# Another order of the steps of one unit in a software-pipelined attention loop, on four engines

## The chip, the cores and the metric

The kernel is written in Bass for one core of a Trainium2 chip. The metric is the device time of one execution in microseconds; 907.91 us is the median of three runs of the kernel before (907.8 to 908.02).

The engines are called as in the profile: PE is TensorE's matmuls, PEld its weight loads, DVE is VectorE, ACT is ScalarE, POOL is GpSimd, SP is SyncE. Each engine works through its own list of instructions in the order in which it is written; an instruction that must wait for a semaphore holds up everything behind it on its engine.

## The reference

Two layers over `x` (32 sequences of 64 tokens, 512 wide). The first mixes channels and adds a gated feed-forward network. The second is windowed attention over a paged cache of keys and values, followed by a mixture of eight experts, two for each token. The change touches the attention and the router beside it:

```python
q = _rope(_rms(q, q_norm_scale), pos); k = _rope(_rms(k, k_norm_scale), pos)
...
k_all = k_blocks[block_tables]...; v_all = v_blocks[block_tables]...
scores = jnp.einsum('bghtd,bgsd->bghts', qg, k_all) * SCALE
allowed = (kpos <= pos) & (kpos > pos - WINDOW)
scores = jnp.where(allowed, scores, -jnp.inf)
p = jax.nn.softmax(scores, axis=-1)
o = jnp.einsum('bghts,bgsd->bghtd', p, v_all)
x1 = o @ Wo.T
...
logits = jnp.clip(xt @ gate_w.T, -50.0, 50.0)
top_w, top_idx = jax.lax.top_k(logits, 2)
```

## The kernel before

The program has three stages: the first layer (to about 435 us in the profile), the attention (435 to 739 us), the experts (from 739 us). The change lies in the attention alone.

The attention goes over 64 **units**. Unit `n` is sequence `q = n // 2` and half of the heads `gp = n % 2`; it has two score tiles `s = 2n, 2n+1` of 128 x 320 (128 rows of queries, 320 keys: the window and the sequence's own 64). Four units, two sequences, are a **pair** `p = n // 4`, and `at = n % 4` is the place in the pair. These are the steps of a unit, with the engine and the line:

- `turn_k(n)`, PE L914: three transposes of the unit's keys, of 128, 128 and 64 rows, into a PSUM bank; `kT_copy(n)` on ACT, L1198, rounds them into `kT_hi`, and `kT_copy(n)` on DVE, L1775, subtracts and writes the rest `kT_lo`.
- `score(n)`, PE L935: six matmuls on 64 rows each, from `kT_hi`, `kT_lo` and the queries `qT_hi`, `qT_lo`. It waits for `kT_lo` of the same unit.
- `masked(s)`, DVE L1797, twice a unit: mask, row minimum and move to SBUF. It waits for the score.
- `exponential(s)`, ACT L1222, twice; then `normalize(s)`, DVE, twice: reciprocal L1802 and scaling L1804.
- `turn_p(s)`, PE L944, twice: three transposes of the probabilities; `pT_copy(s)`, ACT L1227.
- `values(n)`, PE L955: three products (two passes each) with the values, the last of them on 64 rows; `oT_copy(q)`, ACT L1243, once a sequence.

Once a pair come: `turn_q` (PE L921, ACT L1205, DVE `qT_copy` L1781); `project_o` (PE L972, eight passes of 128 x 512) and `y_copy` (ACT L1251); the router, which is `logits` (PE L965), `read_logits` (DVE L1817), `rank` (L1823 to L1828), `choose` (L1831 to L1837), `weigh` (L1843 to L1848) and `places` (PE L978, L979) with `place_entry` (DVE L1855 to L1859); and two pieces of the experts' weights, split by ACT (L1217) and DVE (L1876, or L1867 in the early pairs). DVE makes a mask (`make_mask`, L1788) every other unit. POOL gathers keys and values of each sequence from memory (L541, L549, L558) into one of four buffers, which comes free when `values` of an earlier sequence is done.

Each engine runs a loop over `n` written by hand, with the steps of different units in one turn: in turn `n` PE turns the probabilities of unit `n`, makes the values of `n-1`, the score of `n+2` and the keys of `n+3`, while DVE normalizes `n+1`, masks `n+2` and splits the keys of `n+3`. Nothing but this written order and the semaphores decides what runs when.

## Time and profile before

| what | value |
|---|---|
| median of three runs | 907.91 us |
| the profiled execution | 907.8 us, of which the span from first to last instruction is 906.2 us |
| PE busy in the span | 846.6 us (93%) |
| DVE busy | 657.1 us (73%) |
| ACT busy | 388.3 us (43%) |
| POOL busy | 416.9 us (46%) |
| granted TensorE clock, mean | 0.961 of full speed |
| the chain that ended last | PE 77%, DVE 10%, DMA 5%, issue 3% |

PE's busy time is modelled from pipelined matmuls, so a PE that shows as busy all the time may still have waited a little; its weight loads (PEld) and the steps of the chain show that better. DVE's next instruction may start some 0.1 us before the end of the last one, so costs on DVE are taken from start to start.

### The profile page before, as it was taken

How to read it: one execution, taken by the hardware profiler on the slowest of the kernel's cores; microseconds unless marked ns; L12 is line 12 of the kernel's file. 1: busy time of each engine (PE TensorE's matmuls, PEld its weight loads, DVE VectorE, ACT ScalarE, POOL GpSimd, SP SyncE). 2: the span in 40 equal slices, each digit the busy share in tenths (PEclk: the TensorE clock that was granted, in tenths of full speed). 3: DMA queues.
4: the chain of work that ended last, by engine and by line, in shares of the span. 5: the costliest groups of instructions: out<-in, count | busy, mean ns of one | idle time of the engine just before them, and what ended most of it. 6: DMA issues, size and time to landing. Idle time of an engine off the chain costs nothing.

```text
span 906.2 us, 14777 instructions
## 1 busy us (share of the span) xinstructions
PE 846.6 (93%) x4053; PEld 627.6 (69%) x4053; DVE 657.1 (73%) x1897; ACT 388.3 (43%) x869; POOL 416.9 (46%) x478
## 2 busy tenths in 40 slices
PE   7699999999999999999689999999999959999994
PEld 6688846775678657864567777777677727888883
DVE  5754679976898589959688999999998853444441
ACT  2522233223322332249366678878877711111110
POOL 3311334443434320000376667767776344667872
PEclk9589999999999999999599999999999988999997
DMA  9736354203230331044443434444443126743771
GB/s 246 266 115 216 139 209 167 49 1 94 71 76 1 93 92 43 1 135 165 137 121 103 119 100 132 142 135 141 120 135 95 32 56 199 211 137 82 139 116 23
DMA packets 66356, 105.40 MB, mean 116 GB/s; under 512 B 29811, under 2 KB 31107, under 8 KB 66158
## 3 DMA queue, kind: packets, MB, share of 16 engines
q0 software_dynamic: 30368, 50.69, 22.0%
q1 hardware_dynamic: 34974, 52.14, 17.8%
q10 hardware_dynamic: 944, 1.74, 0.8%
q8 instruction: 32, 0.52, 0.3%
q14 instruction: 38, 0.31, 0.1%
HBM read 91.63 MB, written 37.49 MB: 142 GB/s over the span
## 4 chain that ended last, share of the span: by engine, by line
PE 77%; DVE 10%; DMA 5%; issue 3%; ACT 2%; POOL 1%; SPq 1%; POOLq 0%; DVEq 0%; ACTq 0%
PE bank L821 15%; PE bank L1072 13%; PE bank L955 9%; PE bank L854 8%; PE bank L832 8%; PE bank L972 6%; PE bank L944 5%; PE bank L935 4%; PE bank L914 3%; DMA up_raw<-in_up_t 2%; PE bank L1062 2%; PE bank L965 2%; PE bank L800 1%; DVE rot_a L1673 1%; DVE rot_b L1674 1%
## 5 line engine op out<-in xcount | busy, mean ns | idle before, releaser
L558 POOL DMA_INDIRECT kv_t<-kv_dram,own_new x64 | 65.2, 1018 | 140.5 <-DMA kv_dram<-kv_out 112.2
L854 PE MATMUL bank<-wqkv,x1T 128*128 128x512 f32 x256 | 112.1, 593 | 1.4 <-ACT x1T L1136 1.4
L955 PE MATMUL bank<-pT,kv_t 128*128 128x256 f32 (+1 forms) x384 | 106.0, 396 | 0.0
L1124 ACT ACTIVATE silu<-bank,gs 128x512 f32<-128x512 f32 x44 | 30.4, 690 | 157.6 <-PE bank L821 157.5
L541 POOL DMA_INDIRECT kv_t<-in_kv_cache,own_cache x64 | 69.8, 1091 | 48.0 <-PE bank L955 19.6
L854 PEld LDWEIGHTS bank<-wqkv,x1T 128*128 128x128 f32 x256 | 47.7, 190 | 57.5 <-issue 57.5
L955 PEld LDWEIGHTS bank<-pT,kv_t 128*128 128x128 f32 (+1 forms) x384 | 62.5, 188 | 24.8 <-issue 21.6
L1301 ACT ACTIVATE zT_hi<-bank 128x512 fp32r<-128x512 f32 x44 | 26.4, 599 | 122.5 <-PE bank L1062 122.5
L1222 ACT ACTIVATE prob<-prob,mx 128x320 f32<-128x320 f32 x128 | 70.7, 557 | 13.3 <-DVE mx L1797 13.2
L832 PE MATMUL bank<-down_w,hdn_hi 128*128 128x512 f32 x176 | 69.3, 394 | 7.5 <-DVE hdn_lo L1573 7.5
L1072 PE MATMUL bank<-experts_hi,zT_hi 128*128 x176 | 73.6, 418 | 0.0
L821 PE MATMUL bank<-hT_hi,gate_w 128*128 128x512 f32 x176 | 70.9, 403 | 1.7 <-issue 1.7
L1072 PE MATMUL bank<-experts_hi,zT_lo 128*128 x176 | 69.8, 397 | 0.0
L821 PE MATMUL bank<-hT_lo,gate_w 128*128 128x512 f32 x176 | 69.5, 395 | 0.0
L1072 PE MATMUL bank<-experts_lo,zT_hi 128*128 x176 | 69.5, 395 | 0.0
L821 PE MATMUL bank<-hT_hi,up_w 128*128 128x512 f32 x176 | 69.0, 392 | 0.0
L821 PE MATMUL bank<-hT_lo,up_w 128*128 128x512 f32 x176 | 68.8, 391 | 0.0
L832 PE MATMUL bank<-down_w,hdn_lo 128*128 128x512 f32 x176 | 68.6, 390 | 0.0
L1797 DVE CUSTOM_DVE_ANT_0 prob<-bank,mask 128x320 f32<-128x320 f32 x128 | 57.7, 487 | 10.7 <-PE bank L935 7.2
L1568 DVE SCALAR_TENSOR_TENSOR hdn<-bank,us,silu 128x512 f32<-128x512 f32 x44 | 32.9, 748 | 42.5 <-ACT silu L1124 42.4
L2057 POOL DMA_INDIRECT table_dram<-slot_val,slot_idx x32 | 51.0, 1594 | 25.3 <-POOL slot_val L2054 25.3
L944 PE MATMUL bank<-ident,prob 128*128 128x128 f32 (+1 forms) x384 | 56.8, 281 | 1.4 <-DVE prob L1804 1.4
(338 smaller groups left out, 2083.8 us busy)
## 6 DMA issues: line engine op xcount, KB each, us to landing
table_dram<-wexp POOLq DMA_DIRECT2D x16, 512.0 KB, 2.9
xr<-in_x SPq DMA_DIRECT2D x4, 1024.0 KB, 6.2
yx_dram<-x SPq DMA_DIRECT2D x16, 256.0 KB, 2.2
q_dram<-q_out SPq DMA_DIRECT2D x16, 256.0 KB, 2.1
kv_dram<-kv_out SPq DMA_DIRECT2D x16, 256.0 KB, 2.3
early_stage<-table_dram SPq DMA_DIRECT2D x8, 512.0 KB, 7.9
q_t<-q_dram SPq DMA_DIRECT2D x16, 256.0 KB
stage<-table_dram SPq DMA_DIRECT2D x16, 256.0 KB, 4.1
```

The source lines that it names most:

```text
L541: pool.indirect_dma_start(kv_t[q % KVB][:, c, :], None, kv_cache, bass.IndirectOffsetOnAxis(own_cache[:, at:at + 1], 0), bounds_check=POOL ...
L558: pool.indirect_dma_start(kv_t[q % KVB][0:rows, c, :], None, kv_dram, bass.IndirectOffsetOnAxis(own_new[0:rows, at:at + 1], 0), bounds_che ...
L821: mm = pe.matmul(bk(2 * (i % 2) + half), w[:, k, i * P:(i + 1) * P], part[:, k, :].bitcast(form), start=(k == 0 and n == 0), stop=(k == KT ...
L832: mm = pe.matmul(bk(4 + j), part[:, i % 3, j * P:(j + 1) * P].bitcast(form), down_rows[:, i, :], start=(i == 0 and n == 0), stop=(i == IT ...
L854: mm = pe.matmul(bk(2 * (j % 2) + half), x1T[:, k, j * P:(j + 1) * P], wqkv[:, k, half * T:(half + 1) * T], start=(k == 0), stop=(k == KT ...
L944: mm = pe.transpose(bk(2 + s % 2)[0:rows, c * P:(c + 1) * P], prob[s % PROBS][:, c * P:c * P + rows], ident[:, :])
L955: mm = pe.matmul(bk(O_BANKS[q % 2])[:, gp * 2 * P:(gp + 1) * 2 * P], kv_t[q % KVB][0:rows, c, v:v + 2 * HD], pT[0:rows, n % 2, c, :, :].re ...
L972: mm = pe.matmul(bk(6), rows[:, k, :, :].rearrange("p b t -> p (b t)"), wo[:, k, :], start=(k == 0), stop=(k == KT - 1))
L1072: mm = pe.matmul(bk(4 + i % 2), y[:, i % 2, k, :], w[k][:, bass.ds(e, 1), :].rearrange("p a n -> p (a n)"), start=(k == 0 and n == 0), sto ...
L1222: act.activation(prob[s % PROBS][:, :], prob[s % PROBS][:, :], ACT.Exp, bias=mx[:, s % 8:s % 8 + 1], scale=-1.0, accum_out=rsum[:, s % 8:s ...
L1797: dve.tensor_tensor_reduce(prob[s % PROBS][:, :], bk(s % 2)[:, 0:KEYS], mask[:, s // 4 % 2, :], MASKED, MASKED, ALU.add, ALU.min, mx[:, s ...
L2057: pool.indirect_dma_start(table_dram, bass.IndirectOffsetOnAxis(slot_idx[:, 0:1], 0), slot_val[:, :], None, compute_op=ALU.add).then_inc(e ...
```

## The change

The change adds and removes no instruction. It writes the steps of a turn in another order on three engines, and changes two waits:

- **PE**: `score(n+2)` comes first in the turn, ahead of `turn_p`; `turn_k(n+3)` comes ahead of `values(n-1)`. In the third turn of a pair `project_o(p-1)` comes after `places` and `logits` in place of ahead of them, and its wait for `oT_ready` goes. `turn_k` runs through its three pieces in ascending order, so the 64-row piece is last.
- **DVE**: `masked(n+2)` and `qT_copy` come ahead of `normalize(n+1)`; `rank` comes right after `read_logits`.
- **ACT**: `qT_copy` comes ahead of `pT_copy`, and `kT_copy` ahead of the odd sequence's `oT_copy`. `oT_copy` waits for `y_ps` (the projection) where it waited for `lg_ps` (the logits).

```diff
-                    for c, rows in reversed(list(enumerate(KCH))):
+                    for c, rows in enumerate(KCH):
                         mm = pe.transpose(k_bank(n)[:, c * P:c * P + rows], kv_t[q % KVB][0:rows, c, gp * P:(gp + 1) * P], ident[0:rows, 0:rows])
...
                 for n in range(UNITS):
                     p, at = n // 4, n % 4
+                    if n + 2 < UNITS:
+                        score(n + 2)
                     turn_p(2 * n)
                     turn_p(2 * n + 1)
-                    if n >= 1:
-                        values(n - 1)
-                    if n + 2 < UNITS:
-                        score(n + 2)
                     if n + 3 < UNITS:
                         if at == 3 and p >= 1:
                             pe.wait_ge(lg_read, p)
                         turn_k(n + 3)
+                    if n >= 1:
+                        values(n - 1)
                     if at == 0 and p + 1 < PAIRS:
...
                     if at == 2 and p >= 1:
-                        if p + 1 < PAIRS:
-                            pe.wait_ge(qT_ready, 2 * p + 4)
-                            pe.wait_ge(oT_ready, 2 * p)
-                            project_o(p - 1)
                         pe.wait_ge(kT_ready, min(n + 4, UNITS))
                         if p >= 2:
                             places(p - 2)
                         logits(p - 1)
+                        if p + 1 < PAIRS:
+                            pe.wait_ge(qT_ready, 2 * p + 4)
+                            project_o(p - 1)
...
                 def oT_copy(q):
                     act.wait_ge(o_ps, q + 1)
                     if 2 <= q < B - 2:
-                        act.wait_ge(lg_ps, q // 2)
+                        act.wait_ge(y_ps, q // 2)
...
+                    if at == 1 and p + 1 < PAIRS:
+                        qT_copy(p + 1)
                     if at == 3:
                         oT_copy(2 * p)
                         if 1 <= p < PAIRS - 1:
                             y_copy(p - 1)
                     pT_copy(2 * n)
                     pT_copy(2 * n + 1)
+                    if n + 3 < UNITS:
+                        kT_copy(n + 3)
                     if at == 1 and p >= 1:
                         oT_copy(2 * p - 1)
-                    if at == 1 and p + 1 < PAIRS:
-                        qT_copy(p + 1)
-                    if n + 3 < UNITS:
-                        kT_copy(n + 3)
...
                         read_logits(p - 1)
-                    if n + 1 < UNITS:
-                        normalize(2 * n + 2)
-                        normalize(2 * n + 3)
-                    if at == 3 and p >= 1:
                         rank(p - 1)
                     if n + 2 < UNITS:
                         masked(2 * n + 4)
                         masked(2 * n + 5)
                     if at == 1 and p + 1 < PAIRS:
                         qT_copy(p + 1)
+                    if n + 1 < UNITS:
+                        normalize(2 * n + 2)
+                        normalize(2 * n + 3)
```

In the rows below, `kv_t` with a number is one of the four buffers of keys and values, `prob` with a number one of six probability tiles; `ISA ... <-bank0,mask` is `masked`, and the `ISA mx` row behind it reads its minimum. Line numbers of the kernel after are one lower on ACT and DVE.

On DVE, from the split of one unit's keys to that of the next (the second turn's end and the third turn of a pair), first before:

```order
L1775 TENSOR_TENSOR kT_lo_218<-bank2,kT_hi_191 128x320
L1802 RECIPROCAL rinv_204<-rsum_202 128x1
L1804 TENSOR_SCALAR prob4_223<-prob4_223,rinv_204 128x320
L1802 RECIPROCAL rinv_204<-rsum_202 128x1
L1804 TENSOR_SCALAR prob_5_192<-prob_5_192,rinv_204 128x320
L1797 ISA prob0_219,mx_201<-bank0,mask_188 128x320
L1797 ISA mx_201 128x1
L1797 ISA prob1_220,mx_201<-bank0,mask_188 128x320
L1797 ISA mx_201 128x1
L1775 TENSOR_TENSOR kT_lo_218<-bank2,kT_hi_191 128x320
```

and after the change:

```order
L1774 TENSOR_TENSOR kT_lo_218<-bank2,kT_hi_191 128x320
L1796 ISA prob0_219,mx_201<-bank0,mask_188 128x320
L1796 ISA mx_201 128x1
L1796 ISA prob1_220,mx_201<-bank0,mask_188 128x320
L1796 ISA mx_201 128x1
L1801 RECIPROCAL rinv_204<-rsum_202 128x1
L1803 TENSOR_SCALAR prob4_223<-prob4_223,rinv_204 128x320
L1801 RECIPROCAL rinv_204<-rsum_202 128x1
L1803 TENSOR_SCALAR prob_5_192<-prob_5_192,rinv_204 128x320
L1774 TENSOR_TENSOR kT_lo_218<-bank2,kT_hi_191 128x320
```

The two normalizations, which stood between the split of the keys and the mask, now stand behind the mask, and the mask follows the split of the keys with nothing between.

On PE, the second turn of a pair, before:

```order
L944 MATMUL bank1<-ident_49,prob0_219 128x128 x2
L944 MATMUL bank1<-ident_49,prob0_219 64x128
L944 MATMUL bank1<-ident_49,prob1_220 128x128 x2
L944 MATMUL bank1<-ident_49,prob1_220 64x128
L955 MATMUL bank2<-pT_224,kv_t10_214 128x256 x3
L935 MATMUL bank0<-kT_hi_191,qT_hi_216 128x320 x2
L935 MATMUL bank0<-kT_lo_218,qT_hi_216 128x320 x2
L935 MATMUL bank0<-kT_hi_191,qT_lo_217 128x320 x2
L914 MATMUL bank2<-ident_49,kv_t00_185 128x64
L914 MATMUL bank2<-ident_49,kv_t00_185 128x128 x2
```

and after:

```order
L935 MATMUL bank0<-kT_hi_191,qT_hi_216 128x320 x2
L935 MATMUL bank0<-kT_lo_218,qT_hi_216 128x320 x2
L935 MATMUL bank0<-kT_hi_191,qT_lo_217 128x320 x2
L944 MATMUL bank1<-ident_49,prob0_219 128x128 x2
L944 MATMUL bank1<-ident_49,prob0_219 64x128
L944 MATMUL bank1<-ident_49,prob1_220 128x128 x2
L944 MATMUL bank1<-ident_49,prob1_220 64x128
L914 MATMUL bank2<-ident_49,kv_t00_185 128x128 x2
L914 MATMUL bank2<-ident_49,kv_t00_185 128x64
L955 MATMUL bank2<-pT_224,kv_t10_214 128x256 x3
```

The three rows of the score moved from behind the values to the head of the turn, and the transposes of the keys from the end to ahead of the values.

On PE, the end of a pair's third turn, before:

```order
L955 MATMUL bank2<-pT_224,kv_t10_214 128x256 x3
L935 MATMUL bank0<-kT_hi_191,qT_hi_216 128x320 x2
L935 MATMUL bank0<-kT_lo_218,qT_hi_216 128x320 x2
L935 MATMUL bank0<-kT_hi_191,qT_lo_217 128x320 x2
L914 MATMUL bank2<-ident_49,kv_t00_185 128x64
L914 MATMUL bank2<-ident_49,kv_t00_185 128x128 x2
L972 MATMUL bank3<-wo_187,oT_189 128x512 x4
L978 MATMUL bank2<-ab_225,tri_194 128x16
L979 MATMUL bank2<-counts_226,ones_sq_195 128x16
L965 MATMUL bank2<-wr_57,oT_189 128x8 x4
```

and after, to the head of the fourth turn:

```order
L914 MATMUL bank2<-ident_49,kv_t00_185 128x128 x2
L914 MATMUL bank2<-ident_49,kv_t00_185 128x64
L955 MATMUL bank2<-pT_224,kv_t10_214 128x256 x3
L978 MATMUL bank2<-ab_225,tri_194 128x16
L979 MATMUL bank2<-counts_226,ones_sq_195 128x16
L965 MATMUL bank2<-wr_57,oT_189 128x8 x4
L972 MATMUL bank3<-wo_187,oT_189 128x512 x4
L935 MATMUL bank0<-kT_hi_191,qT_hi_216 128x320 x2
L935 MATMUL bank0<-kT_lo_218,qT_hi_216 128x320 x2
L935 MATMUL bank0<-kT_hi_191,qT_lo_217 128x320 x2
```

The projection (L972) went behind the places and the logits, and what follows it is the score of the fourth turn instead of that turn's transposes.

## Rows read from the trace of the kernel before

**Rows 1.** windows: busy time (x instructions) of each engine in a stretch, granted TensorE clock

```profile
435.00:739.00 304.00, 296.31 (x1738) 214.02 (x1737) 267.45 (x1056) 213.74 (x597) 193.82 (x188) 0.96 0.38 108
577.05:594.56 17.51, 17.51 (x108) 12.64 (x107) 16.41 (x66) 14.13 (x38) 12.29 (x13) 1.00 0.47 137
```

**Rows 2.** waits, 500 to 712 us: engine, waited for, us, times, longest

```profile
ACT oT L1243 <- PE bank L965: 22.4, 13, 3.0
...
PEld bank L944 <- DVE prob L1804: 5.0, 22, 0.5
DVE chosen L1855 <- PE bank L965: 4.0, 2, 2.0
```

**Rows 3.** timeline of DVE: start, us, engine, line, operation, tiles, [idle before]

```profile
580.76 0.75 DVE L1781 TENSOR_TENSOR qT_lo<-bank,qT_hi 128x256 fp32r<-128x256 f32 x2
581.43 0.48 DVE L1775 TENSOR_TENSOR kT_lo<-bank,kT_hi 128x320 fp32r<-128x320 f32 x1
581.83 0.15 DVE L1802 RECIPROCAL rinv<-rsum 128x1 f32<-128x1 f32 x1
...
582.95 0.48 DVE L1797 CUSTOM_DVE_ANT_0 prob<-bank,mask 128x320 f32<-128x320 f32 x1
...
583.77 0.48 DVE L1775 TENSOR_TENSOR kT_lo<-bank,kT_hi 128x320 fp32r<-128x320 f32 x1
584.17 0.54 DVE L1788 SCALAR_TENSOR_TENSOR mask<-jrow,thr,band 128x320 f32<-128x320 f32 x1
584.65 2.12 DVE L1876 TENSOR_TENSOR experts_lo<-stage,experts_hi 128x512 fp32r<-128x512 f32 x2
...
588.53 0.16 DVE L1817 TENSOR_SCALAR lg<-bank 128x8 f32<-128x8 f32 x1
...
589.74 0.15 DVE L1823 TENSOR_REDUCE rt<-lg 128x1 f32<-128x8 f32 x1
...
590.95 0.49 DVE L1797 CUSTOM_DVE_ANT_0 prob<-bank,mask 128x320 f32<-128x320 f32 x1 [0.21 <-DVE gtr L1828]
...
591.77 0.49 DVE L1775 TENSOR_TENSOR kT_lo<-bank,kT_hi 128x320 fp32r<-128x320 f32 x1
...
593.42 0.15 DVE L1802 RECIPROCAL rinv<-rsum 128x1 f32<-128x1 f32 x1
```

**Rows 4.** timeline of TensorE's weight loads, third unit of a pair

```profile
581.41 0.29 PEld L955 LDWEIGHTS bank<-pT,kv_t 64*128 64x128 f32 x2 [0.33 <-issue]
581.99 0.21 PEld L935 LDWEIGHTS bank<-kT_hi,qT_hi 64*128 64x128 f32 x2 [0.28 <-issue]
```

**Rows 5.** timeline of TensorE's matmuls, the same place

```profile
582.38 0.34 PE L935 MATMUL bank<-kT_hi,qT_lo 64*128 64x320 f32 x2
```

**Rows 6.** timeline where DVE waits for a score: matmul, then DVE

```profile
474.33 0.31 PE L935 MATMUL bank<-kT_hi,qT_lo 64*128 64x320 f32 x1
...
474.86 0.49 DVE L1797 CUSTOM_DVE_ANT_0 prob<-bank,mask 128x320 f32<-128x320 f32 x1 [0.68 <-PE bank L935]
```

**Rows 7.** chain of waits, 570 to 600 us: start, us, what

```profile
583.12 3.44 PE bank L972 x8
...
586.68 0.89 PE bank L965 x8
...
593.64 0.44 PE bank L921 x4
...
597.46 0.66 PE bank L944 x6
598.12 1.49 PE bank L955 x6
```

**Rows 8.** timeline of POOL's gathers for the keys and values

```profile
593.65 0.99 POOL L541 DMA_INDIRECT kv_t<-in_kv_cache,own_cache  x1 [1.42 <-PE bank L955]
...
608.75 0.99 POOL L558 DMA_INDIRECT kv_t<-kv_dram,own_new  x1 [0.75 <-issue]
```

**Rows 9.** waits of DVE, 442 to 482 us, the first six units

```profile
DVE prob L1797 <- PE bank L935: 5.8, 6, 2.5
```

## The prediction

> **What bounds the kernel now.** The change lies in one stage, so I first cut the span into stages. The attention takes 304 of 906.2 us [rows 1]. Within it a steady pair of four units takes 17.51 us, PE shows as busy all the time, and DVE for 16.41 us. The share alone does not say which of the two is the bound, so I looked at who waits. In 212 us DVE waits for another engine in only a handful of places (4.0 us in two waits for the logits is all that counts), while PE's weight loads wait 5.0 us in 22 places for probabilities that DVE has just scaled [rows 2]. DVE's timeline shows why: each instruction starts where the last one lets it, from one end of the pair to the other [rows 3]. The 1.1 us between busy time and period are the small steps of the router, each of which waits for its own engine's last result. So DVE is the bound, PE is some 0.4 us a pair behind it, and ACT is far off (14.13 of 17.51 us busy [rows 1]; it waits 22.4 us for PE before `oT_copy` [rows 2]). A saturated DVE has two consequences: nothing can make a pair shorter than DVE's work, and every wait put into DVE's list lengthens the pair in full.
>
> DVE's work by steps, from start to start [rows 3]: two masks 0.82 (582.95 to 583.77), `kT_copy` 0.40, two normalizations 1.12 (581.83 to 582.95; others are a little shorter, I take 1.1), `make_mask` 0.48, `qT_copy` 0.67 and about 0.1 ahead of it, expert pieces with `weigh` and `place_entry` 3.88 (584.65 to 588.53), `rank` with the gap behind it 1.21, `choose` 1.25 (591.77 to 593.42 less 0.40). Four units, two masks and the rest give 4 x 2.32 + 0.96 + 0.77 + 3.88 + 0.08 + 1.21 + 1.25 = 17.4, the 17.51 of the row.
>
> **The loop that the change closes.** Two dependences meet. `score(n+2)` needs `kT_lo` of unit n+2, the last thing that DVE does in turn n-1. `masked(n+2)` needs that score. Before, DVE's next step after `kT_lo` is a pair of normalizations, 1.1 us of work that needs nothing of PE, and the score is made under it. After the change the mask is the next step, and the normalizations stand behind it. Nothing covers the way to PE and back except what a turn happens to have between the two.
>
> The price of the way: `kT_lo` runs 0.48 us from 581.43 to 581.91 [rows 3], and the score's first weight load starts at 581.99, 0.08 later [rows 4]. The last matmul of that score starts at 582.38 and takes 0.34, so it ends at 582.72, 0.73 after the load [rows 5]. Where DVE really waited for a score, the matmul ended at 474.64 and the mask started at 474.86, 0.22 later [rows 6]. Sum: 0.48 + 0.08 + 0.73 + 0.22 = 1.51 us from the start of `kT_lo` to the start of the mask, against 0.40 if nothing is waited for.
>
> Now a pair turn by turn, each from its first mask to the next turn's. Within a turn DVE now does masks, (`qT_copy`), normalizations, `kT_lo`; the last starts 1.92 after the mask, or 2.69 in the second turn.
>
> - Second to third turn: nothing stands between `kT_lo` and the mask. 2.69 + 1.51 = 4.2 us, where the work is 3.1. DVE loses 1.1.
> - First to second turn: `make_mask` (0.48) stands between, so DVE could go on at 1.92 + 0.88 = 2.80. The loop would give 3.43, but PE is later still. Its turn is score 0.52, `turn_p` 0.66, `turn_k` 0.42, `values` 1.49, `turn_q` 0.44 ([rows 7]; the score and `turn_k` from the same stretch) and some 0.2 for changes of form (below), 3.73 in all. It started 1.08 before the mask, so the next score starts at 2.65 and the mask at 2.65 + 0.73 + 0.22 = 3.6. DVE loses 0.8.
> - Fourth to first turn: `choose` stands between, 1.92 + 1.65 = 3.57, and the score is there at about 3.4. No loss.
> - Third to fourth turn: DVE's work is 0.82 + 1.1 + 0.40 + 0.48 + 3.88, then `read_logits`, behind which `rank` must now wait for its result (0.22 in place of 0.08), and `rank` 1.21: 8.1. On PE, places, logits and projection (0.1 + 0.89 + 3.44 [rows 7]) start when `kT_lo` of n+3 is there, 2.5 after the mask, and end at 6.9; score and wait make 7.85. DVE still decides, by 0.25. Before, the projection covered the wait for `kT_lo`; that cover is gone, but `values` now stands in its place and ends at about the same time. `oT_copy` of the fourth turn waits for the projection in place of the logits; both were the last thing of PE's turn, so it starts as late as before, and the keys' rounding behind it is ready some 0.3 us before DVE wants it.
>
> Together 4.2 + 3.6 + 3.57 + 8.1 = 19.5 us a pair, **2.0 us more** than 17.51. What remains free: removing PE's waits for scaled probabilities (0.4 us a pair) gives nothing, as PE is not the bound; `turn_k` ahead of `values` brings the keys earlier to ACT and DVE, which then wait for nothing there, but DVE wants them only after its normalizations.
>
> How often: twelve pairs go at the full price, 24 us. The next has no expert pieces left, so PE's 7.85 decides, and I take 1.7. The last pair has no third mask: 0.7 and another 0.7 in the drain, where unit 63 is normalized later. In the first six units DVE waits 5.8 us for scores as it is [rows 9], held by the first gathers, and my walk through them ends 0.8 later. Sum 24 + 1.7 + 1.4 + 0.8 = 28 us. The profiled execution took 907.8 us (span 906.2), 0.1 from the median, so I forecast **936 us**.
>
> **Changes of form on PE.** Before, the 64-row steps stand together: the last chunk of `values`, the score, the first chunk of `turn_k`. After, the score is followed by 128-row transposes, and the 64-row chunk of `turn_k` stands between 128-row work. The row: a 64-row weight load behind 128-row ones comes 0.33 us late, of which about 0.1 shows as later starts [rows 4]. With two more changes a unit that is 0.2 us a unit, 0.8 a pair.
> The Trainium skill, TensorEngine Tiling (Array Packing), Key Properties, states that changing the tiling mode drains the array while using another tile of the same mode does not; the 0.33 us agrees. By that rule alone the whole price of the change would be on PE.
>
> **The rivals.**
>
> - *PE is the bound, and only the changes of form count.* PE's pair would be 17.51 - 0.4 + 0.8 = 17.9, 0.4 x 14 = 6 us more: 914. For it, PE shows 100% busy; against it, rows 2 and 3. Chance 0.04.
> - *The loop is shorter than I make it.* If the 0.22 of [rows 6] is mostly there where DVE's queue is empty, and the mask behind `make_mask` is covered, only about 1.1 us a pair is lost: 907.8 + 15 = 923. Range 917 to 928. Chance 0.12.
> - *A second queue falls in.* POOL needs 15.1 us from the first to the last gather of two sequences (593.65 to 608.75 [rows 8]), is released by `values`, and `values` now comes later in the turn and `turn_k` earlier. I find some 2 us of slack for it, and 0.3 for ACT behind the projection. If either is gone, or the changes of form hit PE where it leads, a pair takes 20.2 us or more: 0.7 x 14 = 10 more, 946. Range 943 to 955. Chance 0.11.
> - *PE falls to its lower clock.* The granted clock is 1.00 in a steady pair [rows 1]. With idle pieces of about 0.5 to 1 us in half of the turns it could fall, and PE's work of some 17 us a pair would double: well over 1000 us. Chance 0.02.
> - *Faster.* If DVE had slack under which the way to PE and back fits, its gaps would vanish, and the changes would pay: PE's waits (5.0 us) and DVE's for the logits (4.0 us) [rows 2] would go, 907.8 - 9 = 899. The logits do come 3.4 us earlier in the turn than behind the projection. This decides once DVE has over 2 us of slack a pair; the rows show none. Chance 0.02.
> - *The same.* The written order binds, as nothing reorders the lists, so the change does what it says; it would cost nothing only if gain and loss met by chance. Chance 0.02.
>
> **The numbers.** My own case, two bubbles of about 1 us a pair, takes 0.67 and spans 928 to 943. The range reaches from 923 to 946: it takes in half of the shorter loop and of the second queue. A difference under 0.2% (1.8 us) is about what a measurement of this kernel cannot tell from none. Faster 0.02, within 0.2% 0.02, slower 0.96.
>
> **What would show it.** In the profile after, DVE's masks should wait for PE's score (L935) some 26 times in the steady stretch, some 1.1 us before the third turn of a pair and 0.8 before the second, none elsewhere; DVE's busy time unchanged at 657 us; PE's loads for the score waiting for `kT_lo`; the period of a pair 19.5; first layer and experts unchanged. I am wrong in size if the wait is there at one place only, and wrong in kind if DVE has no waits and PE's period grew, or if the waits are for gathers.

## The result and the profile after

| | before | changed |
|---|---|---|
| median, same chip | 907.96 us (4 runs) | 944.06 us (4 runs, 943.89 to 945.83) |
| ratio | | 1.0394 (95% interval 1.0368 to 1.0419) |
| profiled execution, its span | 907.8, 906.2 us | 943.03, 941.5 us |
| PE, DVE busy | 846.6, 657.1 us | 874.3, 656.4 us |
| attention | 435 to 739 us | 435 to 775 us |
| a steady pair | 17.51 us | 19.78 us |

The change costs 36 us. The forecast was 936 us with a range of 923 to 946, so the time lies inside the range, 8 us above the likeliest value. It lies outside the 928 to 943 us that the prediction gave to its own mechanism, and inside the 943 to 955 us of one of its rivals.

The windows of the changed kernel answer to [rows 1]: the whole attention, then one steady pair, cut where the projection starts.

```profile
435.00:775.00 340.00, 325.65 (x1742) 215.72 (x1740) 266.92 (x1058) 210.57 (x597) 190.22 (x188) 0.96 0.34 97
604.10:623.88 19.78, 19.41 (x108) 12.75 (x108) 16.16 (x66) 13.90 (x40) 12.04 (x13) 1.00 0.42 122
```

DVE (third number of each line) does the same work, 266.92 us where it was 267.45. PE (first) has grown from 296.31 to 325.65 us, though it has the same instructions at the same clock. So two things happened at once: DVE got idle time, and PE's steps got longer. The waits from 500 to 740 us show the first:

```profile
POOL kv_t L541 <- PE bank L955: 46.7, 13, 5.1
ACT oT L1242 <- PE bank L972: 43.3, 12, 5.0
DVE prob L1796 <- PE bank L935: 33.7, 37, 2.2
PEld bank L935 <- issue: 21.1, 37, 1.1
...
PEld bank L978 <- DVE kT_lo L1774: 4.1, 12, 0.5
```

Where DVE waited 4.0 us for the logits [rows 2], it now waits 33.7 us in 37 places for a score, three a pair. The weight loads for the score are late in just as many places, which the profile puts down to "issue" and not to `kT_lo`; the row of the weight load further below shows that one of the three waits for `kT_lo` all the same. DVE's timeline of one pair shows where it waits. The number in brackets is the idle time ahead:

```profile
592.32 0.49 DVE L1796 CUSTOM_DVE_ANT_0 prob<-bank,mask 128x320 f32<-128x320 f32 x1
...
594.14 0.48 DVE L1774 TENSOR_TENSOR kT_lo<-bank,kT_hi 128x320 fp32r<-128x320 f32 x1
596.21 0.49 DVE L1796 CUSTOM_DVE_ANT_0 prob<-bank,mask 128x320 f32<-128x320 f32 x1 [1.12 <-PE bank L935]
...
598.69 0.48 DVE L1774 TENSOR_TENSOR kT_lo<-bank,kT_hi 128x320 fp32r<-128x320 f32 x1
600.20 0.49 DVE L1796 CUSTOM_DVE_ANT_0 prob<-bank,mask 128x320 f32<-128x320 f32 x1 [1.02 <-PE bank L935]
...
608.45 0.49 DVE L1796 CUSTOM_DVE_ANT_0 prob<-bank,mask 128x320 f32<-128x320 f32 x1 [0.54 <-PE bank L935]
...
612.09 0.49 DVE L1796 CUSTOM_DVE_ANT_0 prob<-bank,mask 128x320 f32<-128x320 f32 x1
```

Read the third turn first. `kT_lo` starts at 598.69, the mask that needs it through the score at 600.20: 1.51 us, the length of the loop that the prediction worked out. `kT_lo` ends at 599.17. The first weight load of this score starts 0.07 later:

```profile
599.24 0.22 PEld L935 LDWEIGHTS bank<-kT_hi,qT_hi 64*128 64x128 f32 x2 [0.74 <-issue]
```

Its last matmul ends at 599.98 (599.64 and 0.34), and the mask starts 0.22 after that. The other two late loads of a pair (595.28 and 607.57) follow `turn_q` and the projection, not `kT_lo`. From first mask to first mask the four turns take 3.89, 3.99, 8.25 and 3.64 us; the prediction had 3.6, 4.2, 8.1 and 3.57.

The chain of waits of the changed kernel shows the second thing, PE's longer steps, over the second and third turn:

```profile
591.85 0.81 PE bank L944 x6
592.66 0.42 PE bank L914 x3
593.08 1.69 PE bank L955 x6
594.77 0.59 PE bank L921 x4
595.35 0.64 PE bank L935 x6
...
598.90 0.37 issue
599.27 0.71 PE bank L935 x6
```

`turn_p` takes 0.81 us (0.66 in [rows 7]), `turn_q` 0.59 (0.44), `values` 1.69 (1.49). In a whole pair the chain leaves PE for one piece of 0.37 us. PE is thus nearly the bound of the changed kernel as well.

**How the 36 us are spread.** The first mask of a unit marks the same point of DVE's list in both kernels. For unit 0 it starts 1.26 us later after the change (448.33 and 447.07), for unit 12 it is 5.35 us (500.85 and 495.50). The next twelve pairs take 238.05 us in place of 210.24, 27.8 more, so that the mask of unit 60 starts 33.2 us later. The remaining 2.1 of the 35.3 us between the spans come after it.

### The profile page after: what moved, and what is told of

It is laid out like the page before. It is cut to its first block, busy times and chain, and to the rows that moved or that the text cites. A ratio compares the mean times of both kernels' runs of the same rounds, so it can differ in the third digit from the quotient of the medians.

```text
span 941.5 us, 14763 instructions
## 1 busy us (share of the span) xinstructions
PE 874.3 (93%) x4053; PEld 627.3 (67%) x4053; DVE 656.4 (70%) x1897; ACT 384.9 (41%) x869; POOL 418.0 (44%) x478
## 4 chain that ended last, share of the span: by engine, by line
PE 78%; DVE 10%; DMA 5%; issue 3%; ACT 2%; SPq 1%; POOL 1%; POOLq 0%; DVEq 0%; ACTq 0%
PE bank L821 14%; PE bank L1071 13%; PE bank L955 11%; PE bank L832 7%; PE bank L854 7%; PE bank L972 6%; PE bank L944 5%; PE bank L935 4%; PE bank L914 3%; PE bank L1061 2%; DMA up_raw<-in_up_t 2%; PE bank L965 2%; DVE rot_a L1672 1%; PE bank L800 1%; DMA kv_t<-in_kv_cache,own_cache 1%
## 5 line engine op out<-in xcount | busy, mean ns | idle before, releaser
L955 PE MATMUL bank<-pT,kv_t 128*128 128x256 f32 (+1 forms) x384 | 112.1, 412 | 0.0
L541 POOL DMA_INDIRECT kv_t<-in_kv_cache,own_cache x64 | 65.7, 1026 | 82.6 <-PE bank L955 53.8
L1226 ACT ACTIVATE pT<-bank 128x384 f32<-128x384 f32 x128 | 56.0, 492 | 30.7 <-PE bank L944 30.4
L2055 POOL DMA_INDIRECT table_dram<-slot_val,slot_idx x32 | 53.5, 1673 | 25.3 <-POOL slot_val L2052 25.3
```

The costliest lines, as they stand in the source:

```text
L541: pool.indirect_dma_start(kv_t[q % KVB][:, c, :], None, kv_cache, bass.IndirectOffsetOnAxis(own_cache[:, at:at + 1], 0), bounds_check=POOL ...
L955: mm = pe.matmul(bk(O_BANKS[q % 2])[:, gp * 2 * P:(gp + 1) * 2 * P], kv_t[q % KVB][0:rows, c, v:v + 2 * HD], pT[0:rows, n % 2, c, :, :].re ...
L1226: act.activation(pT[:, s // 2 % 2, :, s % 2, :], bk(2 + s % 2)[:, 0:NCH * P].rearrange("p (c t) -> p c t", c=NCH), ACT.Copy).then_inc(pT_r ...
L2055: pool.indirect_dma_start(table_dram, bass.IndirectOffsetOnAxis(slot_idx[:, 0:1], 0), slot_val[:, :], None, compute_op=ALU.add).then_inc(e ...
```

## The experiments

One table for all twelve. The period is the median distance of two `places` (the first weight load of L978) over the first twelve pairs of the profiled execution. "Changes" counts on paper how often in a pair PE goes from 64-row to 128-row steps or back. The kernel before, on the same chips, took 910.76 (e1 to e4), 910.06 (e5 to e8) and 909.82 us (e9 to e12).

| kernel | us | ratio, 95% interval | period | changes | clock, 500 to 700 us |
|---|---|---|---|---|---|
| before | 907.96 | 1 | 17.51 | 8 | 1.00 |
| changed | 944.06 | 1.0394 [1.0368, 1.0419] | 19.78 | 20 | 1.00 |
| e1 only DVE's order | 1005.64 | 1.1047 [1.1002, 1.1091] | 23.90 | 8 | 0.92 |
| e2 all but DVE's order | 933.35 | 1.0258 [1.0224, 1.0293] | 19.14 | 20 | 1.00 |
| e3 changed, 64-row steps grouped | 941.80 | 1.0350 [1.0303, 1.0397] | 19.21 | 12 | 0.99 |
| e4 before, only ascending pieces | 921.04 | 1.0129 [1.0095, 1.0163] | 18.21 | 16 | 1.00 |
| e5 e3 with DVE's order of before | 929.43 | 1.0228 [1.0192, 1.0264] | 18.64 | 12 | 1.00 |
| e6 before, joint reciprocal | 906.33 | 0.9960 [0.9947, 0.9974] | 17.19 | 8 | 1.00 |
| e7 changed, joint reciprocal | 943.12 | 1.0364 [1.0337, 1.0392] | 19.60 | 20 | 1.00 |
| e8 before, projection last | 943.02 | 1.0366 [1.0341, 1.0391] | 20.21 | 8 | 0.93 |
| e9 e5, keys first on ACT | 925.81 | 1.0178 [1.0161, 1.0195] | 18.17 | 12 | 1.00 |
| e10 e3, keys first on ACT | 937.32 | 1.0301 [1.0284, 1.0318] | 19.15 | 12 | 1.00 |
| e11 changed, projection back | 965.93 | 1.0622 [1.0600, 1.0645] | 21.27 | 20 | 0.93 |
| e12 e8 with filler | 924.36 | 1.0162 [1.0145, 1.0179] | 18.48 | 8 | 1.00 |

### e1: only DVE's order

```diff
-                    if n + 1 < UNITS:
-                        normalize(2 * n + 2)
-                        normalize(2 * n + 3)
...
                     if at == 1 and p + 1 < PAIRS:
                         qT_copy(p + 1)
+                    if n + 1 < UNITS:
+                        normalize(2 * n + 2)
+                        normalize(2 * n + 3)
```

(`rank` moves up with it, as in the change.)

> The kernel before with the new order on DVE alone; PE, ACT and their waits as before, so TensorE has no further changes of form. Theory A (the way from kT_lo to PE and back stands uncovered on DVE): DVE loses 1.1 us before a pair's third turn and about 0.6 before the second, rank 0.14; a pair takes 19.3 us, the kernel 932 to 935. Theory B (PE's own work grew by the changes of form and by lost overlap, and decides the changed kernel): PE is as before, so the kernel stays near 908 to 912.

1005.64 us, far outside of both. A longer loop had closed than the one I had walked through. The chain of waits, one turn (start, us, what):

```profile
591.08 0.40 DVE prob L1804
...
591.52 1.04 PE bank L944 x6
592.56 1.21 PE bank L955 x5
...
594.05 0.47 PE bank L935 x2
...
595.22 0.40 DVE prob L1797
...
595.74 0.40 DVE prob L1804
...
596.18 0.82 PE bank L944 x4
```

With PE's order of before, the score of unit n+2 stands behind `turn_p(n)` and `values`. With DVE's new order, the scaling of unit n+1 stands behind the mask of n+2, which needs that score. So scaling, `turn_p`, `values`, score, mask and scaling form one serial loop: 591.52 to 596.18, 4.66 us for a unit, with both engines idle in turn. A part of the time is the clock: it was 0.76 from 602 to 607 us in the same pair, behind a wait of PE of 1.9 us for a scaling. The new order of PE is thus the counterpart that DVE's order needs: with the score first, the loop is gone. The two halves of the change can't be judged one by one and added.

### e2: all of the change but DVE's order

```diff
-                        rank(p - 1)
-                    if n + 2 < UNITS:
-                        masked(2 * n + 4)
-                        masked(2 * n + 5)
-                    if at == 1 and p + 1 < PAIRS:
-                        qT_copy(p + 1)
                     if n + 1 < UNITS:
                         normalize(2 * n + 2)
                         normalize(2 * n + 3)
+                    if at == 3 and p >= 1:
+                        rank(p - 1)
+                    if n + 2 < UNITS:
+                        masked(2 * n + 4)
+                        masked(2 * n + 5)
+                    if at == 1 and p + 1 < PAIRS:
+                        qT_copy(p + 1)
```

> The changed kernel with DVE's order as before: the normalizations cover the way to PE again. Theory A: only the changes of form remain, which the prediction put at 0.8 us a pair of which 0.4 shows, 914. Theory B: in the changed kernel's chain a pair holds 19.4 us of PE's own steps and 0.37 of waiting, so 19.4 us a pair remain, 937 to 941.

933.35 us. The masks' waits for a score shrink from 27.1 to 2.2 us (500 to 700 us in both), and still the pair takes 19.14 us. The window from 500 to 700 us shows PE busy without a gap at full clock:

```profile
500.00:700.00 200.00, 200.00 (x1105) 133.93 (x1105) 173.51 (x682) 139.35 (x388) 132.98 (x124) 1.00 0.42 116
```

The chain consists of PE's steps alone, `turn_p` 0.80 to 0.81, `values` 1.69, `turn_q` 0.59. So PE's own work has risen to 19.1 us a pair. This is a floor under the changed kernel, and the prediction had it at 17.9.

### e3: the 64-row steps grouped again

```diff
                     if n + 2 < UNITS:
                         score(n + 2)
+                    if n + 3 < UNITS:
+                        if at == 3 and p >= 1:
+                            pe.wait_ge(lg_read, p)
+                        turn_k(n + 3)
                     turn_p(2 * n)
                     turn_p(2 * n + 1)
-                    if n + 3 < UNITS:
-                        if at == 3 and p >= 1:
-                            pe.wait_ge(lg_read, p)
-                        turn_k(n + 3)
```

(and `turn_k` starts with its 64-row piece, as before.)

> The changed kernel with turn_k moved right behind the score and its 64-row piece first again, so that the 64-row steps of a turn stand together; everything else of the change stays, DVE's order too. Theory A: the loop is untouched, 930 to 934. Theory B: PE gets back about 0.35 us a unit, 1.4 a pair, so if PE alone decided, a pair would take about 18.0 us and the kernel 915 to 920.

941.80 us, period 19.21: 0.57 less than the changed kernel, for eight changes of form fewer. PE is no longer full (190.44 of 200 us), DVE waits 21.4 us for scores in the same 200 us, and a new path appears through ACT (see e5). This run alone did not separate the costs; e5, e9 and e10 were made for it.

### e4: only the ascending pieces, in the kernel before

```diff
-                    for c, rows in reversed(list(enumerate(KCH))):
+                    for c, rows in enumerate(KCH):
```

> The kernel before with turn_k's three pieces in ascending order and nothing else: two more changes between 64-row and 128-row work in each unit. Theory A (0.1 us each): PE's pair grows by 0.8 to 17.9, 913. Theory B (0.15 to 0.2 each, and the overlap of the score's last matmul with the 64-row transpose lost): 1.2 to 1.6 more on PE, a pair of 18.3 to 18.7, 919 to 925.

The most direct measurement of the disputed term: one line, no instruction moved past another step, 921.04 us, 1.0129 [1.0095, 1.0163]. The chain of one turn, and `turn_q`:

```profile
602.67 0.57 PE bank L914 x3
603.25 0.81 PE bank L944 x6
...
617.71 0.59 PE bank L921 x4
```

`turn_k` takes 0.57 us (0.42 before). Whatever 128-row step follows it also takes 0.15 more: `turn_p` 0.81 in place of 0.66, `turn_q` 0.59 in place of 0.44. These are two more changes of form a unit at 0.15 us each in the chain. The pair grows to 18.21 us. Against e6, where PE alone decides with 8 changes (17.19), that is 1.02 us for eight changes, 0.13 each; e2 against e6 gives 1.95 us for twelve, 0.16 each. The price holds both the change itself and the overlap of neighbouring 64-row steps that it ends; no run separates the two.

### e5: both undone

The edits of e2 and e3 together; on DVE:

```diff
-                        rank(p - 1)
...
+                    if at == 3 and p >= 1:
+                        rank(p - 1)
```

(and the masks and `qT_copy` back behind the normalizations.)

> The changed kernel with both suspected costs taken out: turn_k right behind the score with its 64-row piece first, and DVE's order as before. The places, logits and projection and ACT's order stay as changed. If the loop on DVE (19.2 us a pair in the run with the 64-row steps grouped) and the changes of form on PE (19.1 us a pair in the run with DVE's order undone) are the whole of it, a pair is back at 17.5 to 17.7, the kernel 908 to 912. If something else of the change costs too, over 916.

929.43 us, period 18.64 where 17.5 was expected: something third costs about 1 us a pair. The chain, third turn:

```profile
594.69 0.34 PE bank L944 x3
...
595.05 0.87 ACT pT L1226 x2
595.92 0.33 ACT kT_hi L1197
596.25 1.03 ACT experts_hi L1216
...
597.31 1.06 DVE experts_lo L1875
598.37 0.97 issue
```

`turn_p` now runs later in PE's turn, so ACT's copy of it comes later, and everything that stands behind it in ACT's list too: the keys' high part, then the high part of the experts' piece. DVE waits for that one in the middle of its longest turn.

### e9: keys first on ACT

```diff
+                    if n + 3 < UNITS:
+                        kT_copy(n + 3)
                     pT_copy(2 * n)
                     pT_copy(2 * n + 1)
-                    if n + 3 < UNITS:
-                        kT_copy(n + 3)
```

> The kernel with the masks of before and the 64-row steps grouped took 929.43 us; its period was 18.65 us, and its chain went through ACT: the keys' high part stood behind the two copies of the turned probabilities, which now come later, and so the expert piece behind them came late too. Here ACT copies the keys of n+3 ahead of them, as PE turns them first. Theory (the remainder is ACT's order in the new order of PE): the keys' low part and the score no longer wait, the period goes to 17.5 to 17.7, PE and DVE about even, 908 to 912 us. Rival (the remainder is PE's own steps, which any order with the score ahead of the probabilities pays): the period stays at 18.4 to 18.7, 926 to 930 us, with PE busy all the time.

925.81 us, nearer to the rival. The move is worth 0.47 us a pair (18.64 to 18.17), and PE is then busy 199.05 of 200 us. The rest is PE's own: `turn_q` and the group of places, logits and projection now stand between `values` and the next score, both of which work on 64 rows, which makes four changes of form more than before. At 0.13 to 0.16 each that is 0.5 to 0.6 of the 0.98 us over e6. Some 0.4 us a pair stays unexplained.

### e10: the loop on DVE by itself

The same edit to e3: DVE keeps the changed kernel's order.

> The changed kernel with the 64-row steps grouped took 941.8 us, period 19.22, with ACT late as well. Here only that lateness is taken away, by the keys' copy ahead of the probabilities' copies on ACT. What is left of the three costs is the loop over the keys' low part, the score and the mask on DVE. Theory (the loop costs what the walk over DVE's list gave: 1.1 us ahead of the third turn and 0.8 or less ahead of the second): period 18.9 to 19.3, the mask of the third turn 1.51 us behind the start of the keys' low part, DVE waiting 0.5 to 1.1 us at two places of a pair, 932 to 939 us. Rival (the loop is hidden, since the keys come to DVE sooner): period 17.6 to 18.2, 909 to 918 us.

937.32 us, period 19.15, inside the range of the theory. The masks on DVE, second and third turn:

```profile
593.27 0.49 DVE L1796 CUSTOM_DVE_ANT_0 prob<-bank,mask 128x320 f32<-128x320 f32 x1 [0.67 <-PE bank L935]
...
595.75 0.48 DVE L1774 TENSOR_TENSOR kT_lo<-bank,kT_hi 128x320 fp32r<-128x320 f32 x1
597.25 0.49 DVE L1796 CUSTOM_DVE_ANT_0 prob<-bank,mask 128x320 f32<-128x320 f32 x1 [1.02 <-PE bank L935]
```

595.75 to 597.25 is 1.50 us, the loop again. PE idles here for 0.72 us ahead of the third turn's score, and hardly anywhere else in the pair (190.82 of 200 us busy). So the loop decides this one turn; ahead of the second turn's mask, which waits 0.67 us, PE's steps have no gap. e9 and e10 differ in DVE's order alone: 925.81 against 937.32 us, 18.17 against 19.15 us a pair. DVE's order costs 1.0 us a pair over what PE needs there. 19.15 is 1.64 over the kernel before, but that is not the loop alone, as four more changes of form and the unexplained 0.4 of e9 are in it.

### e6 and e7: less work for DVE

```diff
-                    dve.wait_ge(prob_ready, s + 1)
-                    dve.reciprocal(rinv[:, s % 8:s % 8 + 1], rsum[:, s % 8:s % 8 + 1]).then_inc(rinv_step, 1)
-                    dve.wait_ge(rinv_step, s + 1)
+                    if s % 2 == 0:
+                        dve.wait_ge(prob_ready, s + 2)
+                        dve.reciprocal(rinv[:, s % 8:s % 8 + 2], rsum[:, s % 8:s % 8 + 2]).then_inc(rinv_step, 1)
+                        dve.wait_ge(rinv_step, s // 2 + 1)
```

> The kernel before with one reciprocal for the two tiles of a unit: four fewer a pair, 0.19 us each from start to start, 0.77 us less work for DVE. If DVE was the bound of the kernel before with PE 0.4 behind, the pair falls by 0.4 to 17.1, the kernel 900 to 903. If PE was the bound, no change, 908.

> The changed kernel with one reciprocal for the two tiles of a unit. If the loop through DVE decides there, 0.19 goes from each of the three turns in which DVE or the loop leads, 0.4 to 0.6 a pair, 936 to 938. If PE's own work decides (19.4 of 19.77 us in its chain), at most the 0.37 us of waiting goes, 939 to 944.

One reciprocal for both tiles of a unit saves DVE four instructions a pair. In the kernel before that brings 906.33 us against 910.06 on the same chip, 0.9960 [0.9947, 0.9974], and a period of 17.19: DVE was the bound there, and PE's own work starts to decide 0.3 us below, close to the 0.4 that the prediction read from the trace. It is the one version that beats both kernels. In the changed kernel the same edit takes the period from 19.78 to 19.60, and the ratio to the kernel before from 1.0394 to 1.0364, which the intervals do not tell apart: DVE's work is hardly the limit there any more.

### e8 and e12: the projection, and the clock

e8 is the kernel before with only `project_o` behind places and logits:

```diff
-                        if p + 1 < PAIRS:
-                            pe.wait_ge(qT_ready, 2 * p + 4)
-                            pe.wait_ge(oT_ready, 2 * p)
-                            project_o(p - 1)
                         pe.wait_ge(kT_ready, min(n + 4, UNITS))
                         if p >= 2:
                             places(p - 2)
                         logits(p - 1)
+                        if p + 1 < PAIRS:
+                            pe.wait_ge(qT_ready, 2 * p + 4)
+                            project_o(p - 1)
...
-                        act.wait_ge(lg_ps, q // 2)
+                        act.wait_ge(y_ps, q // 2)
```

> The kernel before with the projection behind places and logits, and oT_copy waiting for it, nothing else. The prediction says that the projection covered the wait for the next kT_lo: in the trace of before that split ends at 584.25 while PE is ready at 582.96, so PE would idle 1.3 us a pair, 0.9 more than its slack, 919 to 922. If that cover is worth nothing, 908.

943.02 us: 33 us more than the kernel before, where 11 to 14 were expected. PE's timeline at that place, then the windows ahead of it, over it and behind it (the granted clock is the third number from the end):

```profile
600.18 0.28 PE L978 MATMUL bank<-ab,tri 128*128 128x16 f32 x1 [1.18 <-DVE kT_lo L1774]
...
600.42 1.04 PE L965 MATMUL bank<-wr,oT 128*128 128x8 f32 x8
601.31 5.38 PE L972 MATMUL bank<-wo,oT 128*128 128x512 f32 x8
```

```profile
590.00:600.20 10.20, 9.02 (x64) 6.92 (x62) 9.60 (x40) 9.02 (x27) 5.99 (x6) 1.00 0.33 94
600.20:606.70 6.50, 6.50 (x20) 3.42 (x21) 5.96 (x24) 2.41 (x6) 5.15 (x5) 0.74 0.58 174
606.70:612.00 5.30, 5.30 (x39) 4.29 (x38) 2.37 (x12) 4.38 (x12) 1.69 (x2) 1.00 0.27 65
```

PE waits 1.18 us for the keys' low part, since the projection no longer covers that wait. Over the next 6.5 us the granted clock has a mean of 0.74: it is 1.00 until 602.2, then 0.50, the lower level of 1.2 GHz, until past 605. Eight passes of the projection take 5.38 us in place of 3.6. This does not come each time. Of the thirteen projections behind such an idle piece (1.17 to 1.26 us) eleven take 5.17 to 5.38 us, and two take 3.68, those at 522.20 and 641.69. The pairs that begin with these two take 18.5 and 18.7 us, about 1 us more than before, which is what the lost cover costs without the clock. e12 fills the idle piece with work that nothing reads, to tell the clock from the place:

```diff
                     if at == 2 and p >= 1:
+                        if p + 1 < PAIRS:
+                            pe.wait_ge(qT_ready, 2 * p + 4)
+                            for k in range(10):
+                                pe.transpose(bk(6)[:, 0:P], ident[:, :], ident[:, :])
                         pe.wait_ge(kT_ready, min(n + 4, UNITS))
```

> The kernel before with only the projection moved took 943.02 us. PE stood idle 1.2 to 1.6 us a pair ahead of places, waiting for the low part of the keys, and the projection behind it ran in 5.2 us in place of 3.44, at a granted clock of 0.74. Here ten transposes of the identity, which nothing reads, run in that idle piece (about 1.2 us by the row of the turned probabilities, 0.82 us for six). They end about when the low part of the keys is there. Theory (the lower clock is the consequence of the idle piece): the projection takes 3.4 to 3.5 us again, the granted clock over 500 to 700 is 0.98 to 1.00, and the time is 919 to 925 us, that is the idle piece alone or a little more. Rival (the projection is slow for where it stands, such as right behind logits or against transfers that run then): it stays at 5.2 us and the time at 941 to 947 us, though PE is busy ahead of it.

924.36 us, as the theory had it. The projection stands at the same place, with the same transfers beside it, at full clock:

```profile
607.28 1.25 PE L1037 MATMUL bank<-ident 128*128 128x128 f32 x10
...
609.75 3.68 PE L972 MATMUL bank<-wo,oT 128*128 128x512 f32 x8
```

```profile
609.75:613.30 3.55, 3.55 (x11) 1.59 (x11) 3.19 (x15) 1.33 (x5) 2.83 (x3) 1.00 0.62 173
```

Ten useless transposes a pair save 18.7 us. The period, 18.48 us, is the 17.19 of PE's own work plus the 1.3 us of filler. The DMA engines are as busy here (0.62) as in e8's slow stretch (0.58), so contention is out as the cause. The Trainium skill, TensorE: Matmul & The Clock Gate, section "A second HAM failure mode: psum-queue depth-cycling", tells of a kernel whose frequent small idle pieces made the clock move between its two levels; e8 against e12 shows the like, a lower clock behind eleven of thirteen idle pieces of 1.2 us, one a pair.

In the changed kernel the clock is 1.00 from 500 to 700 us, so this cost is not in its 19.78 us: `values` stands in the projection's place as the cover, and weight loads of `places` wait only 0.5 us at most.

### e11: the projection back in the changed kernel

```diff
+                        if p + 1 < PAIRS:
+                            pe.wait_ge(qT_ready, 2 * p + 4)
+                            pe.wait_ge(oT_ready, 2 * p)
+                            project_o(p - 1)
                         pe.wait_ge(kT_ready, min(n + 4, UNITS))
                         if p >= 2:
                             places(p - 2)
                         logits(p - 1)
-                        if p + 1 < PAIRS:
-                            pe.wait_ge(qT_ready, 2 * p + 4)
-                            project_o(p - 1)
...
-                        act.wait_ge(y_ps, q // 2)
+                        act.wait_ge(lg_ps, q // 2)
```

> The changed kernel with the projection put back ahead of places and logits; the rest of the change stays. In the changed kernel PE waits at most some 0.35 us a pair there, for the low part of the keys. Theory (PE's own steps decide the pair, and this wait is all that the projection could cover): 0.2 to 0.35 us a pair less, 14 pairs, 3 to 5 us: 939 to 941 us. Rival 1 (the router's steps now come 3.4 us later in DVE's turn, and DVE, whose rank waits for them, becomes the bound of the third turn): 2 to 4 us a pair more, 970 to 1000 us, with DVE waiting for the logits (L965). Rival 2: no difference, 943 to 945 us.

965.93 us. The profiled execution, from which the period and the clock in the table are, took 978.94 us. Three of its twelve pairs take 25.2 us, with the clock at 0.50 for a part of them, so I read from it only a pair at full clock (1.00 from 590 to 611 us), in the chain of waits, and PE's timeline at its end:

```profile
596.87 0.91 PE bank L965 x8
...
597.90 0.17 DVE chosen L1855
...
602.06 0.41 DVE kT_lo L1775
...
602.52 0.71 PE bank L935 x6
```

```profile
602.52 0.41 PE L935 MATMUL bank<-kT_hi,qT_hi 64*128 64x320 f32 x2 [1.20 <-DVE kT_lo L1775]
```

The mechanism is that of the first rival, at 1.4 us a pair (21.16 against 19.78) instead of 2 to 4. DVE's whole list from `place_entry` to `kT_lo` waits for the logits, and the chain goes through it from 597.80 to 602.47. PE works through the fourth turn meanwhile and then stands idle for 1.20 us. In the changed kernel this list runs under the projection. So DVE's new order needs the projection last, as it needs the score first; which step of that order makes it so, no run separates.

## Why the prediction was right, and where it missed

**The direction held, and so did the loop, but the loop is the smaller part.** DVE was the bound before, with PE some 0.3 to 0.4 us behind (e6). The change closes the loop `kT_lo`, score, mask: 1.51 us in the changed kernel, 1.50 in e10, 1.51 forecast. DVE's busy time stayed (656.4 us). What was wrong is how much of the loss it makes, and what bounds the kernel after.

**"Changes of form on PE" was the term that failed.** I took 0.1 us each and eight more a pair, 0.8 us, and let them hide behind DVE, so that of this only some 0.2 us, in the walk through the first turn, enter the sum. The price is 0.13 to 0.16 us, and there are twelve more: I had overlooked the four where `turn_q` and the group of places, logits and projection cut `values` from the next score. Together 1.95 us (e2 against e6). The row I had used shows a load that comes 0.33 us late; I read 0.1 of it as the cost, from how little later the next matmuls seemed to start. e4's step lengths give the cost directly. The rule quoted in the prediction from the Trainium skill (TensorEngine Tiling (Array Packing), Key Properties) agrees with them; by it alone, e2, the loss is 23 us.

**So the bound after was named wrong.** With PE's floor at 19.14 instead of 17.9 us, PE decides two of the four turns and the loop one; at the fourth neither waits for the other. PE's own steps account for 1.63 us of the 2.27 that a pair has grown (19.14 against 17.51). DVE's order adds 0.64 to that (19.78 against 19.14), and 0.98 where PE has less to do (e10 against e9); the forecast had 1.9 for it. No run has the loop with PE's steps as short as before, as e1 closes another loop.

**What was luck.** The period came out only 0.3 us above the forecast 19.5 because two errors met: a term that hardly entered the sum cost 1.6, and the term that made up nearly all of it added 0.6 in place of 1.9. The time of 944.06 us lies in the stated range only because that range also took in part of a rival's.

**Turn by turn.** Second to third: 4.2 forecast, 3.99 measured; DVE loses the 1.1 (1.02), and its own steps up to `kT_lo` take 2.48 where the sum had 2.69. First to second: 3.6 and 3.89; I had PE decide this turn, correctly, with steps too short. Third to fourth: "DVE still decides, by 0.25" was wrong, the mask waits 0.54 us and PE decides. Fourth to first: 3.57 and 3.64, no wait, as said. Instead of 26 waits in 13 pairs there are three a pair, 37 in all.

**How often.** Counted by first masks, as the forecast is: 2.8 us forecast up to the mask of unit 12 (0.8 for the first six units, 2.0 for the next four), 5.35 measured. Of that, 1.3 us are there before the changed order can act (the first `turn_k` starts at 443.25 and 444.52, behind a gather in both kernels). Twelve pairs: 23.7 forecast, 27.8 measured. The rest: 1.4 forecast, 2.1 measured. So the twelve pairs make 4.1 of the 7.3 us by which the sum of 28 fell short of 35.3.

**The router and ACT.** That moving `oT_copy`'s wait and the projection costs nothing here holds, but only through its partners: the same move alone costs 33 us (e8), and taking it out of the change costs some 20 more (e11). ACT's waits for the projection rose from 22.4 to 43.3 us, but no step of ACT is in the changed kernel's chain from 585 to 626 us.

**The rivals.** "PE is the bound, and only the changes of form count" had the right engine and the wrong price. Its 17.9 us should have been 19.1, with which it would have given some 930 us; e2 is that rival with 933.35 us. The rival in which "the changes of form hit PE where it leads" was put at 946 us with a chance of 0.11; it is nearest to the result, and this part of it is what happened. Its other part, the gathers, is not: POOL waits 46.7 us for `values` from 500 to 740 us, and PE never waits for a gather there. The shorter loop and the faster case are ruled out. The lower clock did not appear in the steady pairs of the changed kernel, but e8 shows that it was one missing cover away.

## What to carry to other kernels

When two engines run within a few per cent of each other, cost a reordering on both, and take the larger at each turn: a cost that hides behind the bound of today becomes the next bound. On TensorE, count how often a reordering makes it go between 64-row and 128-row steps; here every change cost 0.13 to 0.16 us, and one reversed loop of three transposes cost 1.3% of the kernel. Before undoing one part of a reordering, look for the loop or the wait that its counterpart keeps away: three of the half-versions (e1, e8, e11) were slower by 3.7 to 10.5%.

## What the runs showed of the hardware

- A change between 64-row and 128-row steps on PE costs 0.13 to 0.16 us, on whichever step comes after it (e4: `turn_q` 0.59 for 0.44, `turn_p` 0.81 for 0.66).
- PE idle for 1.2 us once a pair, in a kernel otherwise at full clock, was followed in eleven of thirteen cases by a projection of 5.2 to 5.4 instead of 3.6 us (e8). In the case shown the granted clock was 0.50 from 2 us behind the idle piece until past 605 us, 0.74 on average over 6.5 us. Ten transposes in that gap brought the clock back to 1.00 and the kernel from 943.02 to 924.36 us (e12). Idle pieces of 0.37 us on PE in the changed kernel, and of 0.72 in e10, left the clock at 1.00.
